# Spreading the seven row-pair terms of a fused Taylor-style layer over more matmul products, and giving the thresholds a step of their own

**Trace summary.** How to read it: one execution, slowest core, us unless ns; L and a number is a source line. 1 busy time by engine, 2 the same in 40 slices (tenths; PEclk the granted TensorE clock), 3 DMA queues, 4 the chain that set the end, 5 groups by cost and what they waited for, 6 DMA issues and landing times.

```text
span 4622.8 us, 53964 instructions; the slowest of 8 cores (4582.3 to 4622.8 us)
## 1 busy us (share of the span) xinstructions
PE 4277.9 (93%) x19276; PEld 1909.0 (41%) x19668; DVE 2412.7 (52%) x4003; ACT 587.9 (13%) x839; POOL 478.1 (10%) x828
## 2 busy tenths in 40 slices
PE   4999999999999999999799989988998999889992
PEld 2444444444444444444344434433443344334441
DVE  4766775555555555555355445544553445452226
ACT  0212121111111111111000000000000112112221
POOL 3000000000000000001000100010001000000004
PEclk8999999999999999999899989999999799999996
DMA  8666665555555555556877887787778677776555
GB/s 124 147 138 122 138 150 107 103 111 103 108 107 104 112 104 103 111 103 146 223 179 159 207 219 158 180 214 191 179 160 233 149 161 163 190 192 141 124 105 218
DMA packets 164466, 691.90 MB, mean 150 GB/s; under 512 B 18408, under 2 KB 26864, under 8 KB 149744
## 3 DMA queue, kind: packets, MB, share of 16 engines
q0 software_dynamic: 115200, 426.49, 52.2%
q1 hardware_dynamic: 49008, 261.93, 15.1%
HBM read 900.10 MB, written 153.22 MB: 228 GB/s over the span
## 4 chain that ended last, share of the span: by engine, by line
PE 85%; DMA 8%; DVE 3%; issue 2%; POOL 1%; ACT 1%; SPq 0%; DVEq 0%; POOLq 0%; ACTq 0%
PE pb L450 75%; PE pb L499 9%; DMA raw<-wstream 3%; DMA mv<-bpairs 2%; DMA mv<-xT 1%; DMA mv<-accd 1%; DMA bpairs<-mv 1%; POOL mv L407 1%; POOL mv L409 1%; PE pb L505 0%; ACT mv L569 0%; DVE aq L683 0%; PE pb L478 0%; PE pb L512 0%; DVE tb L703 0%
## 5 line engine op out<-in xcount | busy, mean ns | idle before, releaser
L450 PE MATMUL pb<-mv,sums 128*128 128x512 bf16 x11993 | 2779.2, 384 | 178.3 <-DMA mv<-bpairs 77.7
L450 PEld LDWEIGHTS pb<-mv,sums 128*128 128x128 bf16 x12240 | 1204.7, 99 | 1655.0 <-issue 286.8
L450 PE MATMUL pb<-mv,raw 128*128 128x512 bf16 x4798 | 1169.9, 385 | 49.8 <-DVE aq L773 39.4
L639 DVE TENSOR_TENSOR sums<-raw 128x512 bf16<-128x512 bf16 x600 | 257.2, 429 | 1649.6 <-DMA raw<-wstream 956.5
L352 POOL DMA_DIRECT2D raw<-wstream x668 | 353.6, 529 | 4057.5 <-PE pb L450 3493.1
L450 PEld LDWEIGHTS pb<-mv,raw 128*128 128x128 bf16 x4896 | 484.7, 99 | 643.9 <-issue 97.7
L578 ACT COPY tb<-pb 128x512 f32<-128x512 f32 x450 | 261.5, 585 | 3089.2 <-PE pb L450 3068.2
L499 PE MATMUL pb<-mv,raw 128*128 128x512 bf16 x1884 | 417.9, 379 | 3.3 <-ACT tb L605 1.4
L640 DVE TENSOR_TENSOR sums<-raw 128x1024 bf16<-128x1024 bf16 x600 | 417.1, 695 | 0.0
L642 DVE TENSOR_TENSOR sums<-raw 128x1024 bf16<-128x1024 bf16 x600 | 417.1, 695 | 0.0
L499 PEld LDWEIGHTS pb<-mv,raw 128*128 128x128 bf16 x1920 | 185.4, 98 | 227.9 <-issue 8.7
(11 more groups left out here) (117 smaller groups left out, 1396.5 us busy)
## 6 DMA issues: line engine op xcount, KB each, us to landing
raw<-wstream POOLq DMA_DIRECT2D x612, 512.0 KB, 5.7
accd<-aq SPq DMA_DIRECT2D x64, 1024.0 KB, 6.8
bpairs<-mv SPq DMA_DIRECT2D x67, 896.0 KB, 4.6
mv<-bpairs POOLq DMA_DIRECT2D x67, 896.0 KB, 31.2
aq<-accd SPq DMA_DIRECT2D x48, 1024.0 KB, 8.1
raw<-wstream POOLq DMA_DIRECT2D x48, 640.0 KB, 7.8
aq<-xT SPq DMA_DIRECT2D x16, 1024.0 KB, 8.0
mv<-accd SPq DMA_DIRECT2D x32, 512.0 KB, 17.8
```

What stands on the lines that cost most here:

```text
L450: ins = E.matmul(pb[BANK[name]][:, :], wsrc[:, ii * 128:(ii + 1) * 128], mvb(s, xi), start=(first and ii == 0), stop=(last and ii == nk - 1))
L639: done(tt(sumb(u, nk, 0), rawb(u, nk, 0), rawb(u, nk, 3), ALU.add), ("sum", u, 0))
```

**Old kernel.**

| | before |
|---|---|
| time, median of 3 runs | 4742.71 us (4631.04 to 5368.52) |
| profiled execution: time / span | 4624.44 us / 4622.8 us |
| PE busy | 4277.9 us (93%) |
| DVE busy | 2412.7 us (52%) |
| ACT busy | 587.9 us (13%) |
| share of the chain that ended last: PE / DMA / DVE / ACT | 85% / 8% / 3% / 1% |
| granted PE clock, cores 0 to 7 | 0.961 to 0.968 of full speed |

**Task.**

```python
# first half of layer 0; S = 1024, F = 9984, hidden 4096, G = 6, THD = 2.5
approx_up = x @ up_w.T                      # "q"
delta = x @ gate_w.T - local_point          # "d"
keep = abs(delta) <= THD
approx_out = approx_up @ local_approx_output.T
for m in 1..6:
    dterm = exp(m*log(abs(delta)) - discount[m-1]) * (sign(delta) if m is odd)
    tmp = dterm * approx_up
    if m > 4: tmp = tmp * keep
    approx_out += tmp @ fuse_weight[:, :, m-1].T
ffn = (silu(x @ ffn_gate_w.T) * (x @ ffn_up_w.T)) @ ffn_down_w.T     # "g", "u"
x = layernorm(x + approx_out + ffn)
# second half: x @ W_base.T + b_base + top-2 LoRA experts, added to x, then layernorm
```

**Change tried.** Six g/u pairs instead of two follow each of the four q/d pairs. Each step of an S row pair is put at the second unit of a product, one step for each product after d; the two thresholds on d are a step by themselves, between the fifth and the sixth term. The same operations are done on the same data.

```diff
--- before.py
+++ after.py
@@ -40,7 +40,7 @@
     f = 0
     for i in range(SP_):
         order += [("q", i), ("d", i)]
-        for _ in range(2):
+        for _ in range(6):
             order += [("g", f), ("u", f)]
             f += 1
     while f < FP:
@@ -105,12 +105,16 @@
     MP_O = {m["n"]: i for i, m in enumerate(mps) if m["kind"] == "o"}
     MP = {(m["kind"], m["idx"]): i for i, m in enumerate(mps[:n_ph_a])}
 
-    term_at = {}
+
+    term_at, keep_at = {}, {}
     for i in range(SP_):
-        ud = mps[MP[("d", i)]]["last"]
-        for m in range(NTERM):
-            term_at[ud + 1 + 2 * m] = (i, m)
-        term_at[ud + 1 + 2 * NTERM] = (i, NTERM)
+        j = MP[("d", i)] + 1
+        for step in range(NTERM + 2):
+            u = mps[j + step]["first"] + 1
+            if step == 5:
+                keep_at[u] = i
+            else:
+                term_at[u] = (i, step - (step > 5))
     last_at = {m["last"]: i for i, m in enumerate(mps)}
 
     stage = {}
@@ -676,11 +680,15 @@
                 else:
                     own(("qm", i, m - 1))
                 if m == 5:
-                    done(E.scalar_tensor_tensor(d, d, THD, d, ALU.is_le, ALU.mult), ("keep1", i))
-                    own(("keep1", i))
-                    done(E.scalar_tensor_tensor(d, d, -THD, d, ALU.is_ge, ALU.mult), ("keep2", i))
                     own(("keep2", i))
                 done(E.scalar_tensor_tensor(q, q, rho[:, m - 1:m], d, ALU.mult, ALU.mult), ("qm", i, m))
+
+            def keep_step(i):
+                d = aq[:, 4 * H:8 * H]
+                own(("qm", i, 4))
+                done(E.scalar_tensor_tensor(d, d, THD, d, ALU.is_le, ALU.mult), ("keep1", i))
+                own(("keep1", i))
+                done(E.scalar_tensor_tensor(d, d, -THD, d, ALU.is_ge, ALU.mult), ("keep2", i))
 
             def post(j):
 
@@ -808,6 +816,8 @@
                     sum_unit(u + 2)
                 if u in term_at:
                     term_step(*term_at[u])
+                if u in keep_at:
+                    keep_step(keep_at[u])
                 mp = mps[un["mp"]]
                 if u == mp["last"]:
                     post_acc(un["mp"]) if mp["kind"] == "o" else post(un["mp"])
```

**After the run.** The edit saved 0.61% of the run time.

The changed kernel takes 4605.84 us in the median of 11 runs (4585.94 to 5064.04), the kernel before 4742.71 us (4613.9 to 5431.03). The ratio is 0.9939, 95% interval 0.9915 to 0.9962, which is about 28 us less. The profiled execution of the changed kernel took 4601.71 us (before 4624.44).

The account below looks back on a forecast made before the run. PE was taken to bound the first stage, up to about 2100 us. Profiled 4624 us less 36 us, about 9 us for each of four stalls, gave about 4590 us; predicted 4592 us, range 4565 to 4690 us.

Parts of the forecast that it names:

- the stalls would go: First stage, row pairs: all four PE waits for ACT's bank copies, 25.1 us in all, were expected to go.
- nothing downstream would take it back: Products spread over full-rate time with DVE busy 84 of 150 us; second-stage loads begin when PE finishes the first.
- The sum, 4624 - 36, about 4590, stated as 4592 us: Whole kernel: profiled 4624 us less 36 us for four stalls, about 4590 us, 0.8% less; 4592 us predicted.
- Its term of 36 us: Four row pairs: each stall worth 40 missing matmuls at 0.219 us, 8.7 us, about 9 us with clock loss.
- a stall costs more than its wait: Around each stall, 20 us at granted clock 0.83 with 55 matmuls issued, so the loss goes beyond the wait.
- the threshold split and the earlier start together remove the stalls: Term, cast, copy chain: a unit earlier, about 6.1 us, and 4.6 us of thresholds together exceed the 6.3 us average wait.
- every step start a unit earlier: Steps of the row pairs: the change was said to start each one unit, 28 matmuls or about 6.1 us, earlier.
- The way to the other side: Gate products: 28 term steps each stalling PE 5 us, adding 140, about 4730 us; slower by over 2% had chance 0.03.
- The count of products: Where steps meet gate products: 56 products after the change instead of 24 before.

**Why the prediction had the stalls right, and what it mis-sized.**

**The cause.** The changed kernel is about 28 us faster (ratio 0.9939, interval 0.9915 to 0.9962) because TensorE no longer stalls once in each of the four row pairs. Before, each core waited four times, 16.3 to 25.1 us in all, for ScalarE's copy out of a PSUM bank; after, no core waits for it. ScalarE was late because in its fixed order the cast of the sixth term stands ahead of the copies, and that term, with the two thresholds ahead of it, was placed in the third unit of a product which already held the fifth. With only the sixth term and what follows it put two units later, and everything else as before, these waits went to nothing on all eight cores and the ratio was 0.9963 (0.9931 to 0.9996).

**That the stalls would go, and nothing downstream would take it back:** right. Cores without a spell of low clock issued 125 more weight loads between 100 and 2000 us, 27 us at 4.635 a us, which is the gain of the whole kernel within its interval.

**The sum, 4624 - 36, about 4590, stated as 4592 us: the step that failed.** Its term of 36 us, 9 us in each of four row pairs, measured 27. By weight loads the slowest core, from which it was read, was indeed 36 us short of the steady rate over 100 to 2000 us (8640 of 8807), but it also had the longest waits of the eight; the mean of the cores was 32.5 us short (8656). And the step took the remaining stretch to run at the full rate, while the changed kernel is still 5.5 us short of it (8781): waits for VectorE's combinations grew from 1.5 us to 4.1 us. The base of the sum was the profiled execution, 4624 us, and not the median before, 4742.71 us. Against that median 4592 us would be 3.2% less, which no step of the sum supports: its own gain is 0.8%, and the measured one is 0.6%.

**That a stall costs more than its wait:** right, and the clock is most of the difference. The net saving of waits is 20.8 - 2.6 = 18 us, and it was worth 27 us. After a stall the matmuls first ran slower; on the core that was slowest before (start, us, instructions; idle before and what ended it):

```profile
349.45 3.52 PE L450 MATMUL pb<-mv,sums 128*128 128x512 bf16 x8 [6.50 <-ACT tb L578]
352.81 1.89 PE L450 MATMUL pb<-mv,raw 128*128 128x512 bf16 x8
```

Eight matmuls at clock 1.00 take 1.89 us, here 3.52 us. What the sixteen matmuls behind each of the four stalls took beyond twice 1.89 us adds up to 7.9 us in the mean of the cores, so by this estimate waits and clock together make 26 of the 27 us. The granted clock was 0.83 in the 20 us around this stall and is 1.00 in stretches without one. The Trainium skill, TensorE: Matmul & The Clock Gate, Part 1, says that the array's clock is 1.2 GHz when it has been idle and 2.4 GHz when it is busy. The trace agrees: right after the stall eight matmuls took nearly twice as long.

**That the threshold split and the earlier start together remove the stalls:** the prediction added 4.6 us of thresholds to 6.1 us of earlier start, as if both were needed. They aren't. The change without its threshold step has a ratio of 0.9933 (0.9909 to 0.9957) and no such wait either, so the split brings nothing there. The split alone, in the old schedule, halves the waits to 10.6 us and gives about 9 us (0.998). Six pairs alone give nothing (0.9997). Nor does every step start a unit earlier, as was written: steps stood at the first and the third unit and now stand at the second, so half of them, the sixth term among these, move forward and the others back. What does the work in the changed kernel is one step a product at its second unit: with the steps at the third unit waits of 8.5 us come back. How much of the lateness before was the wait of the fifth term's cast for a store, 6.4 us in the same series, was not tried by itself.

**The way to the other side, that 28 steps spread over gate products would each hold ScalarE:** didn't happen. A cast waits often for a store in the changed kernel (on the slowest core 199.6 us in eleven waits), but two units ahead of the copies that costs nothing. The count of products was off too: steps stand in 36 of them, 16 before, and not in 56 and 24.

**What to carry to other kernels.**

When one engine does two kinds of work in a fixed order, ask for each piece by when it must have ended for the next piece, and count the units between; the average load doesn't tell. Before spreading work over more of a kernel, look at which single piece ends late: moving one step two units removed all four large stalls, and spreading without moving removed none. Size a stall from the mean of the cores, not from the slowest one alone.

**What the hardware showed that was not expected.**

Two cores of a die ran for some 150 us at a granted clock of 0.81. In the profile of the changed kernel it was cores 2 and 3, from about 100 us, and cores 0 and 1 around 3600 us. Core 3, then core 4 of the same execution (us; PE, PEld, DVE, ACT and POOL busy with the number of instructions, PE clock, DMA share, GB/s):

```profile
100.00:150.00 50.00, 50.00 (x192) 20.76 (x191) 20.88 (x37) 9.29 (x13) 3.70 (x7) 0.81 0.44 70
```

```profile
100.00:150.00 50.00, 50.00 (x234) 22.66 (x232) 25.78 (x44) 9.14 (x13) 4.22 (x8) 1.00 0.59 90
```

In the kernel before it was cores 2 and 3, around 3650 us (core 2):

```profile
3600.00:3650.00 50.00, 49.65 (x199) 20.10 (x202) 20.24 (x36) 9.55 (x11) 3.17 (x6) 0.81 0.71 158
```

191 loads against 232 in 50 us; between 100 and 300 us core 3 issued 802 where 927 is the full rate, which is 27 us, as much as the whole gain. Both profiled executions had such a spell on their slowest core, so it roughly cancels in the comparison of the two. On the die without one, the four cores took 4551.1 to 4571.8 us after and 4586.4 to 4602.7 us before. The Trainium skill, TensorE: Matmul & The Clock Gate, Part 1, tells of a peak-current limiter that takes a die to 81.2% of its clock once three of its cores run dense matmuls, and holds it there while the load lasts. The level agrees with this trace. The extent doesn't, and the measurement decides here: two cores of the die had it and the other two at that moment did not, while matmuls ran dense on all eight, and it ended under the same load. What sets it off was not tried.
